# One plain block instead of two, fourteen pairs of column blocks by another form of seven products, and sums of h made while tiles arrive

## The chip, the cores and the metric

One Trainium2 chip. The same program runs on 8 cores, each with 1024 of the 8192 rows of x (its tokens) and with all of the weight matrix, so the cores share nothing but memory. The metric is the device time of the slowest core, in microseconds (us), as the median of several executions. Engines: PE (TensorE, matmuls), DVE (VectorE), ACT (ScalarE), POOL (GpSimd), SP (SyncE, which only issues DMAs here).

## The reference

With x of 8192 x 4096 and W of 4096 x 4096:

```python
# the attention part runs on arrays of batch 1, where it is x + x: every row's softmax has one entry
x = x + attn(layernorm(x))             # attn(z) = 2 z
x = x + (layernorm(x) @ (aa * tanh(kk * W)).T + bias)
```

So a token's result is a scale s1 and a shift b1 of its own x (its first two terms), plus the product of its normalized row h with the tanh of W, plus the bias.

## The kernel before, in words

**Tiles.** A core holds 8 token tiles (t = 0 to 7) of 128 rows. Each x tile arrives in 4 chunks (SP), DVE makes its statistics (`statistics`, L432) and coefficients (`coefficients`, L442 to L459: a chain of some 17 tiny operations), ACT and POOL normalize two chunks each into `h2b` (L636, L334), PE transposes it by 128x128 blocks (L718), and ACT copies the result into `h2T` (L646), which keeps h transposed for the whole run. Weights arrive as pieces of 512 KB through a ring of 4 buffers (`load_w`, L297), and ACT takes each piece's tanh into bf16 (L628, L684). `ARRIVAL` is the order of x tiles and pieces on SP's queue, `TANH_BEFORE` how many pieces ACT does ahead of each tile.

**Plain blocks.** The first 1024 output columns are two plain blocks of 512: for each tile and block 32 matmuls of 128x512 into a bank (L747), then DVE adds the residual (`evict`, L485) and POOL stores it (`serve`). `tensor_order` writes PE's order by hand: "T" is a chunk's transposes, "U" two matmuls of tile, block and piece, "R" spreads s1 and b1 along the free axis, by 6 matmuls of 512 columns against diagonal matrices that DVE made (L732, `spread`, L560). The matmuls of the second block for tiles 0 to 4 fill PE's time between tiles 5, 6 and 7; those for tiles 5 to 7 follow the last tile.

**Pairs.** The other 3072 columns are 12 pairs (j) of 2 x 128 columns. h is cut in four quarters, `quarter(i, k)`: i the half of the tokens, k the half of the inner dimension; the pair's tanh blocks are B11, B21, B12, B22. Seven products M1 to M7 (Strassen's) give the pair's four output quarters C(i, o), transposed. A product is 16 matmuls of 128x512 (L769) into a bank of its own. DVE makes the sums of h once (`add_tile`, L507), five sums of tanh blocks a pair (`sums`, L528), and 12 reads a pair that add banks into C (`take`, L538 with the bias, L541). POOL loads x transposed into C and scales it (`residual`: C times the s1 row, plus the b1 row, L372 and L376); ACT stores C. The order on each engine is the order of the calls; waits are counts on semaphores.

Of the kernel before, what the change touches and what calls it, by code (L numbers as in the profile page):

```python
# [20 lines left out]
NO = 2  # L21
# [41 lines left out]


def tensor_order():
# [5 lines left out]
    def join(t, ready, filler):  # L71
# [7 lines left out]
        todo.extend(("U", t, 0, q) for q in ready)  # L79

    def products(t):

        todo.extend(("U", t, 0, q) for q in range(PPB))

    def second(p):

        return [("U", t, 1, p) for t in range(EARLY)]

    for p in range(PPB):
        filler = [("U", t, 0, p) for t in joined]  # L90
        if p in JOIN:
            t = len(joined)
            join(t, range(p + 1) if t < 5 else [], filler)
# [3 lines left out]
    products(5)  # L97
    for p in range(3):
        todo += second(p)
    join(6, [], second(3))  # L100
    products(6)
    for p in range(4, 6):
        todo += second(p)
    join(7, [], second(6))
    products(7)
    for p in range(7, PPB):
        todo += second(p)
        if p in (9, 13):
# [7 lines left out]
def build_nc():  # L116
# [64 lines left out]
    ones = sb("ones", [128, 128], BF16)  # L181
# [27 lines left out]
    QUARTERS = [(0, 1), (0, 0), (1, 1), (1, 0)]  # L209
# [118 lines left out]
    def _(gpsimd):  # L328
# [21 lines left out]
        for t in range(NT):  # L350
            normalize(t)
# [464 lines left out]
```

## Time and profile before

| | us |
|---|---|
| runs | 470.60, 470.55, 469.57: median 470.55 |
| profiled execution, span of the slowest core (2) | 469.1 |
| spans of the eight cores | 462.4 to 469.1 |
| PE busy | 433.2 (92%) |
| DVE busy | 321.2 (68%) |
| ACT, POOL busy | 193.8, 209.7 |
| mean DMA rate | 247 GB/s |

The median of the runs lies 1.45 us above the span of the profiled execution. Times in the views are counted from the span's start. A matmul's row shows its whole latency, so durations of matmuls overlap; their pace is read from starts. In a timeline a row is: start, length, engine, line, operation, out<-in, shape, count, and in brackets the engine's idle time just before and what ended it.

### The profile page before, as it was taken

Reading aid. Unit: us, or ns where it says so; the run is one execution under the profiler, and the core shown is the slowest. Engines: PE = TensorE matmul, PEld = TensorE weight load, DVE = VectorE, ACT = ScalarE, POOL = GpSimd, SP = SyncE. Lnnn points to the kernel's source line nnn. Section 1 sums busy time; section 2 is a strip of 40 time slices with the busy share of each in tenths; the row PEclk is TensorE's granted clock in tenths of the full one; section 3 lists DMA queues with packets and bytes.
Section 4 is the critical chain, followed back from the end, with each engine's and each line's share of the span. In section 5 each row is a group of like instructions: output and inputs, shape, how many; then the busy total and the mean of one; then the engine's idle time right before and its main releaser. Section 6 shows DMA issues by size and latency. Waiting matters only on the chain.

```text
span 469.1 us, 7171 instructions; the slowest of 8 cores (462.4 to 469.1 us)
## 1 busy us (share of the span) xinstructions
PE 433.2 (92%) x2250; PEld 207.7 (44%) x2250; DVE 321.2 (68%) x475; ACT 193.8 (41%) x181; POOL 209.7 (45%) x188
## 2 busy tenths in 40 slices
PE   1656698999999999889999999999999999999997
PEld 1633344544444444334444444444444444444444
DVE  1788678587543999999785847465666666677552
ACT  0487768737824423134424242423333333333000
POOL 0222102222440953646747475658482838385300
PEclk9869999999999999999999999999999999999999
DMA  7999999975999719469997979696969495966101
GB/s 176 313 297 301 314 339 287 303 228 171 287 304 319 292 67 313 187 199 314 311 329 208 326 210 324 195 312 217 309 211 343 163 317 195 329 205 250 68 23 68
DMA packets 36469, 116.39 MB, mean 248 GB/s; under 512 B 4816, under 2 KB 5072, under 8 KB 36432
## 3 DMA queue, kind: packets, MB, share of 16 engines
q1 hardware_dynamic: 23472, 84.43, 57.1%
q0 software_dynamic: 5760, 18.88, 12.3%
q10 hardware_dynamic: 7200, 12.62, 7.3%
q8 instruction: 19, 0.31, 0.3%
q14 instruction: 18, 0.15, 0.2%
HBM read 99.14 MB, written 16.78 MB: 247 GB/s over the span
## 4 chain that ended last, share of the span: by engine, by line
PE 69%; DMA 12%; DVE 7%; DVEq 7%; issue 2%; SPq 2%; ACT 2%; ACTq 0%
PE acc L769 55%; PE acc L747 11%; DMA wr<-wpieces 8%; DMA early<-x 4%; DVEq L483 3%; PE acc L718 2%; SPq L291 1%; DVE h2T L507 1%; DVEq L524 1%; DVEq L536 1%; DVE early L507 1%; DVE late L507 1%; DVE late L472 1%; PE acc L732 1%; DVE early L528 1%
## 5 line engine op out<-in xcount | busy, mean ns | idle before, releaser
L684 ACT ACTIVATE late<-wr,consts_sb 128x1024 bf16<-128x1024 f32 x48 | 53.2, 1143 | 99.2 <-PE acc L769 40.8
L684 ACT ACTIVATE early<-wr,consts_sb 128x1024 bf16<-128x1024 f32 x48 | 53.6, 1144 | 83.1 <-PE acc L769 37.0
L769 PE MATMUL acc<-h2T,late 128*128 128x512 bf16 (+1 forms) x400 | 85.0, 370 | 1.3 <-DVE late L528 1.3
L769 PE MATMUL acc<-h2T,early 128*128 128x512 bf16 x384 | 84.8, 379 | 0.0
L747 PE MATMUL acc<-early,h2T 128*128 128x512 bf16 x256 | 59.8, 382 | 5.5 <-ACT early L628 5.4
L769 PEld LDWEIGHTS acc<-h2T,late 128*128 128x128 bf16 x400 | 39.0, 98 | 45.8 <-issue 2.3
L769 PEld LDWEIGHTS acc<-h2T,early 128*128 128x128 bf16 x384 | 37.6, 98 | 45.3
L747 PE MATMUL acc<-late,h2T 128*128 128x512 bf16 x256 | 57.0, 379 | 0.0
L541 DVE SCALAR_TENSOR_TENSOR early<-acc,early 128x512 f32<-128x512 f32 x48 | 33.2, 692 | 32.8 <-PE acc L769 29.3
L541 DVE SCALAR_TENSOR_TENSOR late<-acc,late 128x512 f32<-128x512 f32 x48 | 33.2, 692 | 31.6 <-PE acc L769 28.2
L372 POOL TENSOR_TENSOR early<-early 128x512 f32<-128x512 f32 x24 | 36.6, 1525 | 37.2 <-DMA early<-xt 24.8
L334 POOL TENSOR_SCALAR early<-early,cf 128x1024 bf16<-128x1024 f32 x12 | 17.4, 1458 | 73.7 <-DVE cf L459 73.7
L528 DVE TENSOR_TENSOR early<-early 128x2048 bf16<-128x2048 bf16 x30 | 47.0, 1565 | 2.2 <-ACT early L684 0.4
L372 POOL TENSOR_TENSOR late<-late,early 128x512 f32<-128x512 f32 x24 | 35.5, 1479 | 28.8 <-DMA late<-xt 23.5
L528 DVE TENSOR_TENSOR late<-late 128x2048 bf16<-128x2048 bf16 x30 | 44.0, 1467 | 2.7 <-ACT late L684 1.1
L769 PE MATMUL acc<-early 128*128 128x512 bf16 x192 | 43.4, 379 | 0.0
L769 PE MATMUL acc<-early,late 128*128 128x512 bf16 x192 | 43.4, 379 | 0.0
L376 POOL TENSOR_TENSOR early<-early 128x512 f32<-128x512 f32 x24 | 38.8, 1615 | 3.4
L747 PEld LDWEIGHTS acc<-early,h2T 128*128 128x128 bf16 x256 | 24.2, 99 | 34.3 <-issue 9.1
L376 POOL TENSOR_TENSOR late<-late,early 128x512 f32<-128x512 f32 x24 | 37.1, 1545 | 3.4
L432 DVE BATCH_NORM_STATS2 stats<-early 128x6 f32<-128x512 f32 x48 | 29.5, 681 | 11.8 <-DMA early<-x 11.2
L747 PEld LDWEIGHTS acc<-late,h2T 128*128 128x128 bf16 x256 | 24.8, 98 | 28.8
(59 smaller groups left out, 431.8 us busy)
## 6 DMA issues: line engine op xcount, KB each, us to landing
wr<-wpieces SPq DMA_DIRECT2D x128, 512.0 KB, 7.8
early<-x SPq DMA_DIRECT2D x24, 512.0 KB, 13.8
early<-xt POOLq DMA_DIRECT2D x24, 256.0 KB, 7.3
late<-xt POOLq DMA_DIRECT2D x24, 256.0 KB, 7.1
yt<-early ACTq DMA_DIRECT2D x24, 256.0 KB, 6.1
yt<-late ACTq DMA_DIRECT2D x23, 256.0 KB, 6.0
h2T<-x SPq DMA_DIRECT2D x8, 512.0 KB, 18.6
y<-late POOLq DMA_DIRECT2D x16, 256.0 KB, 7.2
```

The costliest lines, as they stand in the source:

```text
L334: gpsimd.tensor_scalar(h2b[:, c * CW:(c + 1) * CW], x_of[t][:, c * CW:(c + 1) * CW], cf[t % 2][:, 0:1], cf[t % 2][:, 1:2], ALU.mult, ALU.a ...
L372: gpsimd.tensor_tensor(c, c, srow[:, cols], ALU.mult).then_inc(s_sx, 1)
L376: gpsimd.tensor_tensor(c, c, brow[:, cols], ALU.add).then_inc(s_bs[q], 1)
L432: vector.bn_stats(stats[:, 6 * k:6 * k + 6], x_of[t][:, 512 * k:512 * (k + 1)])
L483: vector.drain()
L507: vector.tensor_tensor(out[:, i, :], a[:, i, :], b[:, i, :], op)
L528: vector.tensor_tensor(slot[out, p], slot[a, p], slot[b, p], op).then_inc(s_wc, 1)
L541: vector.scalar_tensor_tensor(c, bank, float(sign), c, ALU.mult, ALU.add).then_inc(s_rd, 1)
L684: scalar.activation(slot[b, j % 2][:, k * PW:(k + 1) * PW], wr[w % RING][:, :], AF.Tanh, bias=0.0, scale=kk[:, :]).then_inc(s_wt, 1)
L718: mm = tensor.transpose(ptr[i % 2][:, q * 128:(q + 1) * 128], h2b[:, c * CW + q * 128:c * CW + (q + 1) * 128], ident[:, :])
L747: mm = tensor.matmul(acc[bank_of[t, ot]][:, :], h2T[:, t * D + k * 128:t * D + (k + 1) * 128], wp[ot % 2][:, k * 512:(k + 1) * 512], start ...
L769: mm = tensor.matmul(acc[bank][:, 128 * cols.start:128 * cols.stop], slot[b, j % 2][:, k * 128:(k + 1) * 128], a[:, cols, k * 128:(k + 1) ...
```

## The change

One plain block of 512 columns is left (`NO = 1`), so 14 pairs instead of 12. The pairs use another form of seven products, P1 to P7 (Winograd's), in which products are summed in the banks: chain X of P1, P6, P7, P4, chain Z of P5, P3, and P2 alone (Y). DVE reads a chain's bank between its products (`TAKE`, `BEFORE`), so there are 7 reads and 4 sums of tanh blocks a pair. The orders of products, reads and sums are written out by three functions. The last pair's P4 goes to two banks of its own, by halves.

```diff
-NO = 2
+NO = 1
-           ("x", 4), ("w", 3), ("x", 5), ("w", 4), ("x", 6), ("w", 3), ("x", 7), ("b", 1)]
-TANH_BEFORE = [1, 4, 7, 10, 13, 16, 20, 26]
+           ("x", 4), ("w", 3), ("x", 5), ("w", 3), ("x", 6), ("w", 2), ("x", 7)]
+TANH_BEFORE = [1, 4, 7, 10, 13, 16, 16, 16]
...
+TAKE = {"r1": ("P1", (0, 0), True), "r2": ("P5", (1, 1), True), "r3": ("P6", (0, 1), True),
+        "r4": ("P2", (0, 0), False), "r5": ("P7", (1, 1), False), "r6": ("P3", (0, 1), False),
+        "r7": ("P4", (1, 0), True), "r8": ("P7", (1, 0), True)}
+BEFORE = {"P6": "r1", "P7": "r3", "P4": "r5", "P3": "r2"}
...
+    for j in range(NP - 1):
+        todo.append((j, "P1"))
+        if j > 0:
+            todo.append((j - 1, "P4"))
+        todo += [(j, m) for m in ("P2", "P5", "P6", "P3", "P7")]
...
-    products(5)
...
+    todo += units(5)[:12]
+    join(6, units(5)[12:])
+    todo += units(6)[:12]
+    join(7, units(6)[12:])
+    todo += units(7)[:6] + [("R", 0)] + units(7)[6:12] + [("R", 1)] + units(7)[12:]
...
+    A_OF = {"P1": (quarter(0, 0), 0), "P2": (quarter(0, 1), 0), "P3": (tiles(sS4), 3), "P4": (quarter(1, 1), 0),
+            "P5": (tiles(sS1), 1), "P6": (tiles(sS2), 2), "P7": (quarter(1, 0), 4)}
+    B_OF = {"P1": ("B11", "B11"), "P2": ("B21", "B21"), "P3": ("B22", "B22"), "P4": ("T2", "T4"),
+            "P5": ("T1", "T1"), "P6": ("T2", "T2"), "P7": ("B12", "T3")}
...
+        def early_sums(i):
+            wait_transposed(vector, 4 + i, NCH - 1)
+            op = add_tile(i, tiles(sS1), quarter(1, 0), quarter(1, 1), ALU.add)
...
+            op = add_tile(i, tiles(sS2), tiles(sS1), quarter(0, 0), ALU.subtract)
...
+            if t >= 5:
+                early_sums(t - 5)
+        evict(5)
+        evict(6)
+        early_sums(3)
...
+        sums(0, ["T1", "T2"])
         evict(7)
+        take(0, ["r1"])
         vector.wait_ge(s_grp, NG)
         for i in range(4):
+            op = add_tile(i, tiles(sS4), quarter(0, 1), tiles(sS2), ALU.subtract)
+        op.then_inc(s_sa, 1)
+        take(0, ["r4"])
+        sums(0, ["T3"])
+        take(0, ["r2"])
+        for i in range(4):
+            op = add_tile(i, quarter(1, 0), quarter(0, 0), quarter(1, 0), ALU.subtract)
+        op.then_inc(s_sa, 1)
+        take(0, ["r3"])
...
+            if t == 7:
+                wait_x_left(scalar, 6)
+                pair_block(0, "B11")
             normalize(t)
...
-                        mm = tensor.matmul(acc[6 + i][:, :], ones[:, :], diag[:, n:n + 512],
+                            mm = tensor.matmul(acc[6 + i][:, 128 * t:128 * (t + 1)],
+                                               sab3[k][:, n:n + 1].to_broadcast([128, 128]), ident[:, :],
...
+            if m == FIRST[v]:
+                kind, n = pfree[j, v]
+                tensor.wait_ge({"ev": s_ev, "rc": s_rc, "rd": s_rd}[kind], n)
+            else:
+                tensor.wait_ge(s_rd, nth_read[j, BEFORE[m]])
```

PE around tiles 5, 6 and 7. Before (L718 transposes, L747 plain matmuls; `late` is the second block's tanh, `early` the first's):

```order
L747 MATMUL acc<-early,h2T 128x512 x34
L747 MATMUL acc<-late,h2T 128x512 x30
L718 MATMUL acc<-consts_sb,early 128x128 x16
L747 MATMUL acc<-late,h2T 128x512 x4
L718 MATMUL acc<-consts_sb,early 128x128 x8
L747 MATMUL acc<-late,h2T 128x512 x4
L718 MATMUL acc<-consts_sb,early 128x128 x8
L747 MATMUL acc<-late,h2T 128x512 x2
L747 MATMUL acc<-early,h2T 128x512 x32
L747 MATMUL acc<-late,h2T 128x512 x20
L718 MATMUL acc<-consts_sb,early 128x128 x16
```

The 64 matmuls ahead of tile 6's first transposes and the 54 between its last and tile 7's become 26 and 24, as the second block's are gone and tile 5's own are spread over both sides. Now (L731 transposes, L762 plain matmuls):

```order
L762 MATMUL acc<-wp,h2T 128x512 x26
L731 MATMUL acc<-consts_sb,h2b 128x128 x16
L762 MATMUL acc<-wp,h2T 128x512 x4
L731 MATMUL acc<-consts_sb,h2b 128x128 x8
L762 MATMUL acc<-wp,h2T 128x512 x4
L731 MATMUL acc<-consts_sb,h2b 128x128 x8
L762 MATMUL acc<-wp,h2T 128x512 x24
L731 MATMUL acc<-consts_sb,h2b 128x128 x16
```

After tile 7's transposes PE then has 40 plain matmuls and the 48 small ones of "R" before the first product.

DVE between the coefficients of tile 6 and the statistics of tile 7, before (L472 the residual's first part, L485 an eviction):

```order
L459 TENSOR_SCALAR cf<-cf,mv 128x1
L472 SCALAR_TENSOR_TENSOR late<-early,sab,late 128x512
L485 SCALAR_TENSOR_TENSOR late<-acc,sab,late 128x512
L432 BN_STATS stats<-early 128x6 x8
L434 BN_AGGR mv<-stats 128x2
```

Two half sums of h (L504, names `sS`) now stand where the eviction stood; the eviction moved behind tile 7. Now:

```order
L475 TENSOR_SCALAR cf<-cf,mv 128x1
L481 SCALAR_TENSOR_TENSOR yb<-xa,sab,yb 128x512
L504 TENSOR_TENSOR sS<-h2T 128x2048
L504 TENSOR_TENSOR sS<-sS,h2T 128x2048
L448 BN_STATS stats<-xb 128x6 x8
L450 BN_AGGR mv<-stats 128x2
```

DVE in the first pair, before (L507 sums of h, L528 sums of tanh blocks, L538 and L541 reads of banks):

```order
L507 TENSOR_TENSOR h2T<-h2T 128x2048
L507 TENSOR_TENSOR late<-h2T 128x2048 x4
L541 SCALAR_TENSOR_TENSOR early<-acc,early 128x512 x2
L528 TENSOR_TENSOR early<-early 128x2048
L538 SCALAR_TENSOR_TENSOR early<-acc,bcol,early 128x512
L541 SCALAR_TENSOR_TENSOR early<-acc,early 128x512 x3
L528 TENSOR_TENSOR late<-late 128x2048 x2
```

All sums of h stand ahead of the first read. Now eight operations of them lie between reads (L488 the last eviction, L560 sums of tanh blocks, L504 sums of h, L572 and L575 reads of banks):

```order
L560 TENSOR_TENSOR h2b<-xa,h2b 128x2048
L488 SCALAR_TENSOR_TENSOR yb<-acc,sab,yb 128x512
L572 SCALAR_TENSOR_TENSOR xb<-acc,bcol,xb 128x512
L504 TENSOR_TENSOR wp<-h2T,sS 128x2048 x4
L575 TENSOR_TENSOR xb<-acc,xb 128x512
L560 TENSOR_TENSOR xa<-xa 128x2048
L572 SCALAR_TENSOR_TENSOR xb<-acc,bcol,xb 128x512
L504 TENSOR_TENSOR h2T<-h2T 128x2048 x4
L572 SCALAR_TENSOR_TENSOR xb<-acc,bcol,xb 128x512
```

These are T2, evict(7), r1, the four operations of S4, r4, T3, r2, the four that turn `quarter(1, 0)` into its difference, and r3: PE's P3 waits for S4 and r2, its P7 for the difference, T3 and r3.

## Rows read from the trace of the kernel before

**Rows 1.** Spans and granted clock of cores.

```profile
core 2: 469.1 us, clock 0.985
core 3: 462.4 us, clock 0.978
```

**Rows 2.** Chain that ended last, core 2: start, length, what.

```profile
206.84 259.21 PE acc L769 x1216
```

**Rows 3.** Timeline of PE, core 2, the products' beginning.

```profile
172.63 3.62 PE L769 MATMUL acc<-early 128*128 128x512 bf16 x16
...
194.83 3.61 PE L769 MATMUL acc<-late,early 128*128 128x512 bf16 x16 [1.31 <-DVE early L528]
...
206.84 3.61 PE L769 MATMUL acc<-h2T,late 128*128 128x512 bf16 x16 [1.33 <-DVE late L528]
```

**Rows 4.** Windows of core 2: stretch, then PE, PEld, DVE, ACT, POOL busy, clock, DMA.

```profile
320.00:360.00 40.00, 40.00 (x187) 18.12 (x186) 25.67 (x29) 17.72 (x16) 23.58 (x21) 1.00 0.81 261
```

**Rows 5.** Timeline of PE, core 2, tiles 5 to 7.

```profile
85.16 1.06 PE L718 MATMUL acc<-consts_sb,early 128*128 128x128 bf16 x16
86.06 1.03 PE L747 MATMUL acc<-early,h2T 128*128 128x512 bf16 x4
...
88.78 6.42 PE L747 MATMUL acc<-early,h2T 128*128 128x512 bf16 x29
...
102.91 1.20 PE L718 MATMUL acc<-consts_sb,early 128*128 128x128 bf16 x16 [0.16 <-issue]
...
107.02 7.07 PE L747 MATMUL acc<-early,h2T 128*128 128x512 bf16 x32
...
118.89 1.05 PE L718 MATMUL acc<-consts_sb,early 128*128 128x128 bf16 x16 [0.49 <-ACT early L636]
```

**Rows 6.** Timeline of DVE, core 2, around tiles 6 and 7.

```profile
86.77 0.75 DVE L485 SCALAR_TENSOR_TENSOR late<-acc,sab,late 128x512 f32<-128x512 f32 x1 [4.57 <-PE acc L747]
...
91.09 4.83 DVE L432 BATCH_NORM_STATS2 stats<-early 128x6 f32<-128x512 f32 x8
...
102.36 0.75 DVE L485 SCALAR_TENSOR_TENSOR late<-acc,sab,late 128x512 f32<-128x512 f32 x1 [0.17 <-issue]
103.03 4.83 DVE L432 BATCH_NORM_STATS2 stats<-early 128x6 f32<-128x512 f32 x8
```

**Rows 7.** Timeline of ACT, core 2, normalizing tiles 6 and 7.

```profile
101.42 2.37 ACT L636 ACTIVATE early<-early,cf 128x1024 bf16<-128x1024 f32 x2 [7.21 <-DVE cf L459]
...
117.41 2.36 ACT L636 ACTIVATE early<-early,cf 128x1024 bf16<-128x1024 f32 x2
```

**Rows 8.** Timeline of POOL, core 2, normalizing tiles 6 and 7.

```profile
101.50 2.93 POOL L334 TENSOR_SCALAR early<-early,cf 128x1024 bf16<-128x1024 f32 x2 [17.06 <-DVE cf L459]
113.79 2.95 POOL L334 TENSOR_SCALAR early<-early,cf 128x1024 bf16<-128x1024 f32 x2 [9.36 <-DVE cf L459]
```

**Rows 9.** Timeline of DVE, core 2: sums of h.

```profile
130.84 4.62 DVE L507 TENSOR_TENSOR early<-h2T 128x2048 bf16<-128x2048 bf16 x4
...
156.01 8.02 DVE L507 TENSOR_TENSOR h2T<-h2T 128x2048 bf16<-128x2048 bf16 x4
```

**Rows 10.** Timeline of POOL, core 2: residual operations, the first beside the second row above.

```profile
156.28 2.25 POOL L372 TENSOR_TENSOR early<-early 128x512 f32<-128x512 f32 x1
...
305.86 1.27 POOL L372 TENSOR_TENSOR early<-early 128x512 f32<-128x512 f32 x1 [4.19 <-DMA early<-xt]
```

**Rows 11.** Timeline of PE, core 2, waits for tiles in the first 60 us.

```profile
32.67 1.86 PE L718 MATMUL acc<-consts_sb,early 128*128 128x128 bf16 x16 [2.54 <-ACT early L636]
...
45.28 1.17 PE L718 MATMUL acc<-consts_sb,early 128*128 128x128 bf16 x16 [2.15 <-ACT early L636]
```

**Rows 12.** Windows of core 2, PE alone: stretch, length, busy, granted clock, DMA.

```profile
32.00:33.00 1.00, 0.33 (x4) 0.50 1.00 225
...
36.00:37.00 1.00, 1.00 (x12) 0.53 0.99 295
```

**Rows 13.** Groups of instructions: weight loads of products, with the mean of one.

```profile
L769 PEld LDWEIGHTS acc<-h2T,late 128*128 128x128 bf16 x400 | 39.0, 98 | 45.8 <-issue 2.3
```

More of the change, by code:

```diff
@@ L69, in tensor_order, with units, join @@
     joined = []
-    def join(t, ready, filler):
+    def units(t):
+        return [("U", t, q) for q in range(PPB)]
+    def join(t, filler):
         todo.extend([("T", t, 0), ("T", t, 1)])
@@ L78, in join @@
         todo.extend(filler[4:])
[L79 to L87, printed above, removed]
     for p in range(PPB):
-        filler = [("U", t, 0, p) for t in joined]
+        filler = [("U", t, p) for t in joined]
         if p in JOIN:
             t = len(joined)
-            join(t, range(p + 1) if t < 5 else [], filler)
+            join(t, filler)
+            if t < 5:
+                todo += [("U", t, q) for q in range(p + 1)]
             joined.append(t)
@@ L578, in _ @@
[L578 to L587 removed]
+                    vector.tensor_tensor(c, bank[:, :], c, ALU.add).then_inc(s_rd, 1)
+        sums(0, ["T1", "T2"])
@@ new lines, in _ @@
+            op = add_tile(i, tiles(sS4), quarter(0, 1), tiles(sS2), ALU.subtract)
+        op.then_inc(s_sa, 1)
+        take(0, ["r4"])
[3 more added lines that the diff above has]
+            op = add_tile(i, quarter(1, 0), quarter(0, 0), quarter(1, 0), ALU.subtract)
+        op.then_inc(s_sa, 1)
+        take(0, ["r3"])
+        sums(0, ["T4"])
+        take(0, ["r6", "r5"])
+        sums(1, ["T1", "T2", "T3"])
+        for j in range(1, NP):
+            more = j + 1 < NP
+            take(j, ["r1"])
+            if more:
+                sums(j + 1, ["T1"])
+            take(j - 1, ["r7"])
+            if more:
+                sums(j + 1, ["T2"])
+                take(j, ["r4"])
+                sums(j + 1, ["T3"])
+                take(j, ["r2", "r3"])
+            else:
+                take(j, ["r2", "r3"])
+            sums(j, ["T4"])
+            take(j, ["r6", "r5"] if more else ["r4", "r5", "r8", "r6"])
@@ L621, in _, with tanh_piece @@
+        j = NP - 1
+        vector.drain()
+        for half in range(2):
+            vector.wait_ge(s_mm, nth_product[LAST] + half)
+            cols = slice(256 * half, 256 * half + 256)
+            c = C(j, (1, 0))[:, cols]
+            vector.tensor_tensor(c, acc[last_banks[half][0]][:, cols], c, ALU.add).then_inc(s_rd, 1)
     @block.scalar
     def _(scalar):
-        def tanh_piece(w):
-            ot, p = divmod(w, PPB)
-            if p == 0 and ot >= 2:
-                scalar.wait_ge(s_grp, last_of[ot - 2] + 1)
+        def tanh_piece(w, out):
@@ new lines, in _ @@
+        pair_block(1, "B11")
+        pair_block(1, "B21")
+        for j in range(NP):
+            if j > 0:
+                store(j - 1, (1, 1), "r5")
+            if j + 1 < NP:
+                pair_block(j + 1, "B12")
+                pair_block(j + 1, "B22")
+            if j > 0:
+                store(j - 1, (1, 0), "r7")
+            if j + 1 < NP:
+                store(j, (0, 0), "r4")
+            if j + 2 < NP:
+                pair_block(j + 2, "B11")
+                pair_block(j + 2, "B21")
+            if j + 1 < NP:
+                store(j, (0, 1), "r6")
@@ L773, in _ @@
                     mm.then_inc(s_mm, 1)
+                continue
+            if m == FIRST[v]:
+                kind, n = pfree[j, v]
+                tensor.wait_ge({"ev": s_ev, "rc": s_rc, "rd": s_rd}[kind], n)
+            else:
+                tensor.wait_ge(s_rd, nth_read[j, BEFORE[m]])
+            for k in range(16):
+                mm = tensor.matmul(acc[pbank[j, v]][:, :], slot[b, j % 2][:, k * 128:(k + 1) * 128],
+                                   a[:, :, k * 128:(k + 1) * 128],
+                                   start=(k == 0 and m == FIRST[v]), stop=(k == 15),
+                                   skip_group_check=(m != FIRST[v]))
```

508 lines of the change are left out of this document (216 added, 292 removed).

## The prediction

> **What bounds the kernel now.** I read the spans first: the metric is the slowest core's, core 2's 469.1 us, and its clock is near full [rows 1]. Next the chain that ended last: its end is one stretch of 259.21 us of products on PE, nothing else [rows 2]. A window inside it shows PE busy in all 40 us at clock 1.00, DVE in 25.7, POOL in 23.6 [rows 4]: in the pairs PE alone sets the time. The reader should take the pace of a product from starts, not from lengths: the tenth product starts at 206.84 and the 84th ends at 466.05, so 75 products take 259.21 us, **3.456 us each**, 0.216 us a matmul. The first starts at 172.63; nine products would take 31.1 us and take 34.2, so the first two pairs lose 3.1 us, in two waits for DVE [rows 3]. What lies behind the last product (read, store) is 469.1 - 466.05 = 3.05 us. So the span is 172.63 + 84 x 3.456 + 3.1 + 3.05 = 469.1.
>
> The question is then when the first product can start. In the tiles' stage, PE reaches tile 6 at 102.75 and starts it at 102.91, with 0.16 us idle [rows 5]; its coefficients came at 101.4, when ACT and POOL begin to normalize [rows 7, 8]. So PE and DVE arrive together there: PE had 64 matmuls of the second block to do meanwhile. DVE got there by a chain of its own: five evictions, the first of which waited for PE until 86.77, statistics of tile 6 from 91.09, coefficients to 101.4 [rows 6].
>
> **What the change takes from PE.** Products: 98 x 3.456 = 338.7 us, for 290.3 before: +48.4. Plain matmuls: 256 fewer, -55.3. Net 6.9 us less work. R has 48 matmuls of 128 columns for 12 of 512 (2.6 us). No row shows a weight load from one repeated column. If it pairs like a transpose (16 in 0.90 us between 85.16 and 86.06, 0.056 each [rows 5]), R takes 2.7 us; if the load of 98 ns [rows 13] were not overlapped at all, 48 x 0.154 = 7.4. I take 2.7, as transposes load weights too. Summing in a bank that DVE reads between is not in the trace; its matmuls are the same in shape, so I take the same pace, with a wait for a read (0.75 us) per product as the upper end and no gain below. Program order puts another product between each of those pairs, so I take none.
>
> **What it takes from PE's cover.** Tile 6: up to 88.78 the orders agree. Then PE has 26 plain matmuls (5.6 us), is done at 94.4 and waits until 102.9, as before: the chain on DVE is unchanged there (the half sums of tile 4, two operations, fit into the 4.57 us in which DVE waited for PE ahead of 86.77 [rows 6]). That is 8.5 us idle. The granted clock was at half from 32.67 to 36.95 after an idle time of 2.54 us [rows 11, 12], while 2.15 us cost nothing, so tile 6 runs at half speed for 4.3 us; this is hidden, because PE waits again for tile 7.
>
> Tile 7: on DVE two half sums replace one eviction ahead of its statistics. One alone takes 4.62 / 4 = 1.16 us, one beside POOL's reads 8.02 / 4 = 2.0 [rows 9]. The first falls beside POOL's normalizing of tile 6 (101.5 to 104.4 [rows 8]), so 2.0 + 1.16 + 0.15 = 3.3 us for 0.7: statistics start at 105.6, not 103.03, and coefficients come 2.6 later, at 116.4. Before, ACT held tile 7 until 117.41 with tanh pieces, long after POOL had begun at 113.79 [rows 7, 8]; now only two pieces stand there, done by then. From the start of normalizing to the first transpose is 102.91 - 101.42 = 1.5 us: **tile 7 starts at 117.9**, 1.0 sooner than before. PE has been idle since about 114, so it is at half clock again.
>
> From there to the first product: tile 7's transposes with 8 matmuls 3.7 us (the stretch 102.91 to 107.02 less two matmuls [rows 5]), 32 matmuls 6.9, R 2.7, half clock 4.3 / 2 = 2.15 (0 if the clock holds). **First product: 133.35** (131.2 warm), against 172.63: -39.3.
>
> **The first pair.** Before, all sums of h were made ahead of the first read. Now PE's P3 and P7 stand behind this sequence on DVE, after T2 and the last eviction: r1, four operations of S4, r4, T3, r2, four for the difference, r3. With S the start of P1, r1 can't end before S + 4.6 (P1 and 0.75 for the read, with hand-over); T2 waits for the last pieces of B22, so I put S + 5.5. From when the rows of s1 and b1 are copied (about S - 0.6), POOL runs seven residuals in a row, which read two tensors each. In the trace exactly this pairing cost 2.0 us a half sum, and POOL's operation 2.25 for 1.27 [rows 9, 10]. So: S4 8.0, r4 0.85, T3 2.1, r2 0.85, the difference 8.0, r3 0.85 gives S + 26.2. PE, having done P1, P2, P5, P6 (13.8) and P3, would be at P7 at S + 17.3; it starts at about S + 26.3: **9.0 us** lost, and as PE idles over 3 us on both sides of P3, P7 runs at half clock too: 2.15. Alone, without POOL in the way, the sequence ends at S + 17.8: 0.6 lost. I take 9.0 + 2.15 = 11.15, since the row with POOL beside it is the same pairing, and keep 0.6 as the lower end.
>
> **What costs nothing.** In a later pair DVE has 7 reads and 4 sums where it had 12 and 5, in PE's 24.2 us; it had slack before [rows 4]. P3 follows P5 by one product, so r2 has 3.5 us for an operation of 0.75. ACT takes as many pieces as before (128). POOL's second-block stores and reloads go, and eight more residuals come; if POOL fell behind, r1 would wait, but it has a whole pair of lead. Fewer pieces ahead of tile 7 let DMA rest, but DVE sets tiles 6 and 7.
>
> **The sum.** 133.35 + 338.7 + 11.15 + 3.05 = **486.25** of span against 469.1. The median of the runs lay 1.45 above the traced span, so **487.7 us**, 3.6% slower. A difference of 0.3% (1.4 us) is about what a measurement of this kernel can tell from none.
>
> **A rule of the Trainium skill weighed.** The row says a half sum beside POOL takes 2.0 us [rows 9]. The page "SBUF — State Buffer", section "Who interferes with whom", says that a VectorE instruction with two inputs in SBUF and a GpSimd instruction that reads SBUF exclude each other for the whole instruction, not by sharing a rate. By that rule a half sum might wait for a whole operation of POOL each time. The trace's 2.0 is less than that, so I stay with the row.
>
> **Rivals.**
> - *POOL is not in the way* (it is late, or the two interleave better): first pair 0.6, so 477.1; with a warm tile 7, 475.0. For it: outside busy stretches a half sum took 1.16. Against: the same pairing in rows 9 and 10, and seven residuals queued. Chance 0.20.
> - *Each half sum waits out a whole POOL operation*: 1.16 + 1.27 = 2.43 for 2.0 in nine operations, +3.9: 491.6. Against: 8.02 for four. R's loads not overlapped (+4.7) would land near. Together 0.09.
> - *Every pair waits*: the chained banks cost PE one wait a pair, of the size in rows 3 (1.3 us): 13 x 1.3 = 17, so 505. For it: each product of a chain waits for a read, and DVE's order mixes reads with sums that wait for ACT and for weights. Against: 3.5 us and more between. Chance 0.08.
> - *Faster*: tiles 6 and 7 come as soon as PE is free, because two pieces fewer cross DMA ahead of tile 7, and PE closes tiles 0 to 4 sooner, which starts DVE's chain sooner. Then from 88.8 PE has 5.6 + 3.7 + 5.2 + 3.7 + 6.9 + 2.7 = 27.8 us of work, the first product starts at 116.6 and the time is 116.6 + 338.7 + 0.6 + 3.05 + 1.45 = 460.4. The point that decides: first product plus the first pair's loss below 127.4. Against: the first piece that is dropped follows tile 5's loads, and PE's and DVE's work up to 88.8 is unchanged. Chance 0.06.
> - Something between that ends within 0.3%: 0.02.
>
> **Numbers.** The forecast has 0.55. The range 475 to 492 takes in the first two rivals with it, 0.84 of the chance. Slower 0.92, same 0.02, faster 0.06.
>
> **What would show it.** Right: tile 6's first transposes near 103 after some 8 us of idle PE, tile 7's near 118, half clock in windows after both; the first product near 133; on DVE, L504's groups of four near 8 us; PE idle before P3 and P7 of the first pair, for DVE; afterwards 3.456 us a product to the end. Wrong: a first product before 127, no wait of PE in the first pair, or waits in each later one.

## The result, and the profile after

The change made the kernel slower: the median is 489.5 us for 470.6 us of the kernel before, run beside it, ratio 1.0405 (95% interval 1.0382 to 1.0428). The forecast was 487.7 us. (A few single executions were disturbed, one of the change at 562.72 us among them; they are left out of every ratio here.)

The spans by core, of the slowest, which is core 2 again, and of the fastest:

```profile
core 2: 488.0 us, clock 0.957
...
core 6: 477.2 us, clock 0.957
```

The timeline of PE on core 2 from the end of the common part (start, length, operation, and in brackets the idle time ahead of it with what ended it) answers to [rows 3, 5]:

```profile
90.41 5.78 PE L762 MATMUL acc<-wp,h2T 128*128 128x512 bf16 x26
104.55 1.01 PE L731 MATMUL acc<-consts_sb,h2b 128*128 128x128 bf16 x8 [8.36 <-ACT h2b L646]
...
118.97 1.87 PE L731 MATMUL acc<-consts_sb,h2b 128*128 128x128 bf16 x16 [3.29 <-ACT h2b L646]
...
126.57 1.50 PE L746 MATMUL acc<-consts_sb,sab 128*128 128x128 bf16 x24
127.91 2.75 PE L762 MATMUL acc<-wp,h2T 128*128 128x512 bf16 x12
...
133.57 7.07 PE L796 MATMUL acc<-h2T,xa 128*128 128x512 bf16 x32
...
153.32 5.04 PE L796 MATMUL acc<-wp,xa 128*128 128x512 bf16 x16 [5.78 <-DVE xb L572]
162.14 5.30 PE L796 MATMUL acc<-h2T,xa 128*128 128x512 bf16 x16 [3.78 <-DVE xb L572]
167.28 3.62 PE L796 MATMUL acc<-h2T,wp 128*128 128x512 bf16 x16
```

Read it from the top. After 26 plain matmuls PE has nothing to do for 8.36 us, until tile 6 is normalized; it waits again 3.29 us for tile 7. The 24 matmuls of half of R (the spreading of s1 and b1) take 127.91 - 126.57 = 1.34 us, 0.056 each. The first product starts at 133.57. P3 and P7 (at 153.32 and 162.14) wait for DVE's reads. From then on nothing waits on the path, as the chain that ended last shows (the first line shown is the last piece of B22, which landed at 127.40 + 9.14 = 136.54):

```profile
127.40 9.14 DMA wr<-wpieces
...
162.14 319.55 PE acc L796 x1472
481.70 3.51 PE acc L785 x32
```

The seventh product starts at 167.28 and the last, number 98, at 481.70: 91 products in 314.42 us, 3.455 us each. So the span is 133.57 + 98 x 3.455 + the first pair's loss (167.28 - 133.57 - 6 x 3.455 = 12.98) + 2.85 behind the products' work = 488.0. From the seventh product to the end all eight cores take 320.7 us; they differ only ahead of it.

DVE on core 2, around tile 7 and in the first pair, answers to [rows 6, 9]:

```profile
105.03 1.98 DVE L504 TENSOR_TENSOR sS<-sS,h2T 128x2048 bf16<-128x2048 bf16 x1
106.94 4.83 DVE L448 BATCH_NORM_STATS2 stats<-xb 128x6 f32<-128x512 f32 x8
...
137.92 1.96 DVE L560 TENSOR_TENSOR h2b<-xa,h2b 128x2048 bf16<-128x2048 bf16 x1 [5.64 <-ACT xa L622]
...
140.88 0.75 DVE L572 SCALAR_TENSOR_TENSOR xb<-acc,bcol,xb 128x512 f32<-128x512 f32 x1
141.55 8.57 DVE L504 TENSOR_TENSOR wp<-h2T,sS 128x2048 bf16<-128x2048 bf16 x4
...
153.09 8.06 DVE L504 TENSOR_TENSOR h2T<-h2T 128x2048 bf16<-128x2048 bf16 x4
161.25 0.75 DVE L572 SCALAR_TENSOR_TENSOR xb<-acc,bcol,xb 128x512 f32<-128x512 f32 x1
```

The row at 137.92 is T2, which waited for ACT's tanh of B22; behind it come r1 (140.88), the four operations of S4, the four of the difference, and r3 (161.25).

POOL on core 2, normalizing tiles 6 and 7 and one residual operation during S4, answers to [rows 8, 10]:

```profile
103.13 4.95 POOL L363 TENSOR_SCALAR h2b<-xa,cf 128x1024 bf16<-128x1024 f32 x2 [14.72 <-DVE cf L475]
...
117.58 2.36 POOL L363 TENSOR_SCALAR h2b<-xb,cf 128x1024 bf16<-128x1024 f32 x2 [6.68 <-DVE cf L475]
...
146.80 2.24 POOL L386 TENSOR_TENSOR yb<-yb,xb 128x512 f32<-128x512 f32 x1
149.19 2.07 POOL L390 TENSOR_TENSOR yb<-yb,xb 128x512 f32<-128x512 f32 x1
```

Windows of core 2 (stretch, length, busy time of PE, PEld, DVE, ACT, POOL, then granted clock, DMA share, GB/s); the last one answers to [rows 4]:

```profile
99.00:101.00 2.00, 0.00 (x0) 0.00 (x0) 1.45 (x9) 0.00 (x0) 0.00 (x0) 0.50 0.00 0
107.00:108.00 1.00, 1.00 (x5) 0.44 (x4) 1.00 (x3) 0.70 (x1) 1.00 (x1) 0.50 0.00 0
120.00:121.00 1.00, 1.00 (x9) 0.78 (x8) 0.96 (x3) 0.93 (x2) 0.00 (x0) 0.50 0.12 16
...
122.00:123.00 1.00, 1.00 (x12) 0.70 (x11) 0.93 (x2) 0.08 (x2) 1.00 (x3) 0.95 0.21 12
...
320.00:360.00 40.00, 40.00 (x187) 18.09 (x185) 17.48 (x19) 13.23 (x12) 22.43 (x20) 1.00 0.93 255
```

On this core the clock is at half (0.50, 1.2 GHz) behind both waits for a tile. Behind the wait for tile 7 that holds for four of the eight cores only: cores 1, 2, 4 and 7, which had waited 2.48 to 3.29 us, took 14.60 to 14.77 us from tile 7 to the first product, and cores 0, 3, 5 and 6, which had waited 1.95 to 2.31 us, took 13.26. In the pairs PE is still busy in all 40 us; DVE has only 17.5 us to do there for 25.7. The change unloaded an engine that was not the bound.

### The profile page after: what moved, and what is told of

It reads as the page before. It is cut to its first block, busy times and chain, and to the rows that moved or that the text cites. A ratio compares the mean times of both kernels' runs of the same rounds, so it can differ in the third digit from the quotient of the medians.

```text
span 488.0 us, 7186 instructions; the slowest of 8 cores (477.2 to 488.0 us)
## 1 busy us (share of the span) xinstructions
PE 435.7 (89%) x2254; PEld 211.9 (43%) x2254; DVE 260.5 (53%) x402; ACT 193.5 (40%) x181; POOL 227.8 (47%) x196
## 3 DMA queue, kind: packets, MB, share of 16 engines
q0 software_dynamic: 5120, 16.78, 13.3%
## 4 chain that ended last, share of the span: by engine, by line
PE 73%; DVE 9%; DMA 8%; DVEq 3%; ACT 2%; issue 2%; SPq 0%; ACTq 0%
PE acc L796 65%; PE acc L762 5%; DMA h2T<-x 4%; DVE stats L448 2%; DMA xa<-x 2%; PE acc L731 2%; DMA wr<-wpieces 2%; DVE wp L504 1%; DVE h2T L504 1%; DVEq L570 1%; ACT h2b L646 1%; DVEq L449 1%; PE acc L785 1%; ACT xa L622 1%; ACT wp L622 0%
## 5 line engine op out<-in xcount | busy, mean ns | idle before, releaser
L622 ACT ACTIVATE wp<-wr,consts_sb 128x1024 bf16<-128x1024 f32 x72 | 79.6, 1143 | 106.3 <-DVE yb L575 58.0
L622 ACT ACTIVATE xa<-wr,consts_sb 128x1024 bf16<-128x1024 f32 x56 | 61.0, 1140 | 90.8 <-DVE xb L575 49.5
L796 PE MATMUL acc<-h2T,xa 128*128 128x512 bf16 x336 | 77.5, 385 | 3.8 <-DVE xb L572 3.8
L796 PE MATMUL acc<-h2T,wp 128*128 128x512 bf16 x336 | 75.8, 379 | 0.0
L762 PE MATMUL acc<-wp,h2T 128*128 128x512 bf16 x256 | 64.2, 399 | 6.6 <-ACT wp L622 6.5
L386 POOL TENSOR_TENSOR yb<-yb,xb 128x512 f32<-128x512 f32 x28 | 43.1, 1541 | 29.1 <-DMA yb<-xt 29.0
L386 POOL TENSOR_TENSOR xb<-xb 128x512 f32<-128x512 f32 x28 | 38.2, 1364 | 35.7 <-DMA xb<-xt 30.4
L796 PEld LDWEIGHTS acc<-h2T,xa 128*128 128x128 bf16 x336 | 33.2, 99 | 44.9 <-issue 6.4
L572 DVE SCALAR_TENSOR_TENSOR yb<-acc,bcol,yb 128x512 f32<-128x512 f32 x28 | 21.0, 751 | 54.3 <-PE acc L796 54.1
L796 PE MATMUL acc<-sS,h2b 128*128 128x512 bf16 x224 | 49.5, 379 | 0.0
L796 PE MATMUL acc<-sS,yb 128*128 128x512 bf16 x224 | 49.5, 379 | 0.0
L572 DVE SCALAR_TENSOR_TENSOR xb<-acc,bcol,xb 128x512 f32<-128x512 f32 x28 | 21.0, 751 | 49.7 <-PE acc L796 49.3
L390 POOL TENSOR_TENSOR yb<-yb,xb 128x512 f32<-128x512 f32 x28 | 43.8, 1562 | 4.0
L731 PE MATMUL acc<-consts_sb,h2b 128*128 128x128 bf16 x256 | 23.7, 259 | 23.0 <-ACT h2b L646 21.8
L390 POOL TENSOR_TENSOR xb<-xb 128x512 f32<-128x512 f32 x28 | 41.1, 1466 | 4.0
L762 PEld LDWEIGHTS acc<-wp,h2T 128*128 128x128 bf16 x256 | 24.9, 102 | 34.4 <-issue 12.0
L731 PEld LDWEIGHTS acc<-consts_sb,h2b 128*128 128x128 bf16 x256 | 20.6, 118 | 31.6 <-issue 29.7
L575 DVE TENSOR_TENSOR yb<-acc,yb 128x512 f32<-128x512 f32 x21 | 14.5, 692 | 36.5 <-PE acc L796 36.5
L575 DVE TENSOR_TENSOR xb<-acc,xb 128x512 f32<-128x512 f32 x21 | 14.5, 692 | 35.5 <-PE acc L796 35.4
## 6 DMA issues: line engine op xcount, KB each, us to landing
xa<-x SPq DMA_DIRECT2D x12, 512.0 KB, 12.8
```

The lines of the kernel that those rows point to most:

```text
L386: gpsimd.tensor_tensor(c, c, srow[:, cols], ALU.mult).then_inc(s_sx, 1)
L390: gpsimd.tensor_tensor(c, c, brow[:, cols], ALU.add).then_inc(s_bs[q], 1)
L572: vector.scalar_tensor_tensor(c, bank[:, :], bcol[:, 2 * j + q[1]:2 * j + q[1] + 1], c, ALU.add, ALU.add).then_inc(s_rd, 1)
L575: vector.tensor_tensor(c, bank[:, :], c, ALU.add).then_inc(s_rd, 1)
L622: scalar.activation(out, wr[w % RING][:, :], AF.Tanh, bias=0.0, scale=kk[:, :]).then_inc(s_wt, 1)
L731: mm = tensor.transpose(ptr[i % 2][:, q * 128:(q + 1) * 128], h2b[:, c * CW + q * 128:c * CW + (q + 1) * 128], ident[:, :])
```

## The experiments

**1. POOL's residuals out of the way.** The theory: half of the first pair's sequence on DVE is slow only because POOL works beside it.

```diff
         serve(7)
+        gpsimd.wait_ge(s_sa, 4)
         residual(0, C21)
```

> POOL does the residuals of the first pair's quarters (0,0), (1,1) and (0,1) as before and then waits until DVE has made the last sum of h; nothing else is changed. Theory: half sums beside POOL's reads cost 2.0 us for 1.16, and the first pair pays this in sequence. Then S4's four operations take 4.7 to 5.5 us (8.57 in the changed kernel), the difference's four 4.7 (8.06), PE starts P7 of the first pair some 6.5 to 7 us sooner after the first product, P7 perhaps at full clock (1.7 more): time 480 to 483, about 1.020 to 1.028 of the kernel before. Rival (the first pair waits for the weights of B22 and for the order on DVE, POOL is not in the way): groups of four stay near 8 us, time within 1.5 us of the change's 489.5 (1.040). Rival 2: POOL's residuals, now later, make reads of the second pair wait: the gain is given back there.

Measured: 480.55 us, ratio 1.0214 (1.0167 to 1.0261). T2 and DVE's two groups of four, core 6, of this run:

```profile
138.31 1.23 DVE L561 TENSOR_TENSOR h2b<-xa,h2b 128x2048 bf16<-128x2048 bf16 x1 [7.63 <-ACT xa L623]
...
141.21 4.62 DVE L505 TENSOR_TENSOR wp<-h2T,sS 128x2048 bf16<-128x2048 bf16 x4
...
148.69 4.62 DVE L505 TENSOR_TENSOR h2T<-h2T 128x2048 bf16<-128x2048 bf16 x4
```

PE of the same core:

```profile
131.97 7.07 PE L797 MATMUL acc<-h2T,xa 128*128 128x512 bf16 x32
...
148.92 5.18 PE L797 MATMUL acc<-wp,xa 128*128 128x512 bf16 x16 [2.98 <-ACT wp L623]
...
157.75 3.62 PE L797 MATMUL acc<-h2T,wp 128*128 128x512 bf16 x16
```

The 8.57 and 8.06 us became 4.62 each. The products started at 131.97 and the seventh at 157.75, so the pair lost 157.75 - 131.97 - 6 x 3.455 = 5.05 us instead of 12.98; over all cores it lost 4.0 to 5.1 us for 11.2 to 15.1 in the change. So POOL beside DVE was worth some 7.9 us of the pair's loss, shown by taking it away. What is left is P3's wait of 2.98 us and, behind it, P3 at the lower clock. P3 waits for r2, which ended on DVE at 148.77 (the row names an ACT piece that ended at the same time and that P3 does not use); r2 is late since T2 at the head of the sequence waits 7.63 us for ACT's tanh of B22.

**2. S4 ahead of T2 and r1**, into the time in which DVE waits for B22.

```diff
-        sums(0, ["T1", "T2"])
+        sums(0, ["T1"])
         evict(7)
-        vector.wait_ge(s_bc, 16)
-        take(0, ["r1"])
         vector.wait_ge(s_grp, NG)
...
         op.then_inc(s_sa, 1)
+        sums(0, ["T2"])
+        vector.wait_ge(s_bc, 16)
+        take(0, ["r1"])
         take(0, ["r4"])
```

> DVE makes S4 of the first pair ahead of T2, right after the last eviction, in the time in which it stood waiting for B22's tanh; POOL as in the change. Theory: what is lost in the first pair is DVE's sequence behind that wait, so 5 us sooner at P7 (from 28.6 us behind the first product to some 23.5), groups of four still near 8 us: time 484 to 486, 1.029 to 1.033 of the kernel before. Rival (weights are late in the first pair): T2 and r1 stay where they are, the rest behind them moves by the 8.6 us of S4, so P7 is 8 us sooner: time 480 to 482. Rival (POOL alone): nothing, 489.

Measured: 486.19 us, ratio 1.0315 (1.0275 to 1.0356). PE, core 7, the fourth product (P6):

```profile
143.97 5.30 PE L797 MATMUL acc<-sS,h2b 128*128 128x512 bf16 x16 [2.39 <-DVE xb L572]
```

S4 took 8.77 us beside POOL and now held r1, for which P6 waits. P7 started 25.4 us behind the first product on every core, for 27.0 to 30.7 in the change. So the order alone gains 3 to 4 us of the 19, as the theory had it for the time; the rival by which POOL alone matters is out. POOL beside DVE costs more than the order does, and it eats part of what the order gains.

**3. Evictions behind the coefficients.** Tile 6's coefficients stood behind five evictions on DVE.

```diff
-            if t == 6:
-                for i in range(5):
-                    evict(i)
             statistics(t)
...
             coefficients(t)
+            if t == 6:
+                evict(0)
+                evict(1)
             if t == 7:
+                for i in range(2, 5):
+                    evict(i)
                 split_coefficients()
```

(POOL's stores of those five move behind its normalizing of tile 7.)

> The evictions of tiles 0 to 4 move on DVE from ahead of tile 6's statistics to behind its coefficients (two) and behind tile 7's (three), their stores on POOL behind the normalizing of tile 7. Theory (DVE's chain sets tiles 6 and 7): tile 6's first transposes come 5 us sooner, near 99 for 104.5, tile 7's 2 to 4 us sooner, the first product too: time 485.5 to 487.5, 1.032 to 1.036 of the kernel before. Rival (the arrival of x sets them): tile 6 waits for x's chunks, at most 1 us sooner, time 488.5 to 489.5.

Measured: 486.97 us, ratio 1.0341 (1.0294 to 1.0387). PE, core 0:

```profile
126.80 7.07 PE L797 MATMUL acc<-h2T,xa 128*128 128x512 bf16 x32
...
150.06 5.02 PE L797 MATMUL acc<-wp,xa 128*128 128x512 bf16 x16 [8.78 <-DVE xb L573]
```

DVE of the same core, T2 of the first pair:

```profile
134.11 1.65 DVE L561 TENSOR_TENSOR h2b<-xa,h2b 128x2048 bf16<-128x2048 bf16 x1 [8.60 <-ACT xa L623]
```

Cores differ in when tile 5 comes, so count from its first transposes, 82.91 here and 86.80 on core 2 of the change: the first product starts 43.9 us behind them for 46.8, 2.9 us gained. Tile 6 follows tile 5 by 13.2 us for 17.75, but tile 7 follows tile 6 by 16.0 for 14.4. The seventh product started at 164.23, so the pair lost 16.7 us on this core, 3.7 more. B22's last piece lands no sooner: counted from tile 5 it is 49.8 us behind in both runs, and T2 waited 8.60 us for ACT's tanh of it. This compares the slowest core of each run; as a mean of the eight cores, 3.1 us are gained ahead of the first product and the pair loses 14.1 us for 12.6.

**4. The sums made as tiles arrive, moved behind tile 7.** This undoes one part of the change.

```diff
-            if t >= 5:
-                early_sums(t - 5)
+            if t == 7:
+                for i in range(3):
+                    early_sums(i)
```

> The sums of h for tiles 4 and 5 (of the eight operations that the change makes while tiles arrive, the first four) are made behind tile 7's coefficients instead of ahead of tile 6's and tile 7's statistics; this undoes that part of the change. Theory: two of them cost tile 7 3.2 us ahead of its statistics, so tile 7 starts 11.2 us behind tile 6 for 14.4, PE has no idle time in between and stays at full clock: first product 3 to 5 us sooner, time 484.5 to 487, 1.030 to 1.035. Rival (they fill idle time of DVE and cost nothing, tile 7 waits for ACT or for x): tile 7 at the same time, 489; or the sums, now late, hold P5 and P6 of the first pair: 490 to 493.

Measured: ratio 1.0265 (1.0208 to 1.0322), from two runs, 482.9 and 483.3 us; better than expected. PE, core 6:

```profile
102.97 1.87 PE L732 MATMUL acc<-consts_sb,h2b 128*128 128x128 bf16 x16 [8.36 <-ACT h2b L647]
...
114.21 1.05 PE L732 MATMUL acc<-consts_sb,h2b 128*128 128x128 bf16 x16 [0.94 <-ACT h2b L647]
...
127.47 7.07 PE L797 MATMUL acc<-h2T,xa 128*128 128x512 bf16 x32
```

Tile 7 follows tile 6 by 11.24 us instead of 14.42, the 3.2 us of the two half sums; its wait shrinks to 0.94 us, and with that the half clock behind it goes: from tile 7 to the first product it takes 13.26 us on all eight cores, where four cores of the change took 14.60 to 14.77. The pair's loss is about what it was (12.8 us on this core). POOL's normalizing of tile 6, 4.95 us in the change, took 2.94 us here without a half sum beside it.

**5. Experiments 1, 3 and 4 together.**

> The three edits of the first, third and fourth run together: POOL waits in the first pair, the evictions of tiles 0 to 4 and the first sums of h stand behind the statistics of tiles 6 and 7. Theory: they act on two separate losses (the wait for tiles 6 and 7, and the first pair) and on DVE's chain in two separate places, so they add up. Tile 6 near 97 and tile 7 some 11 us behind it, first product near 121 (133.6 in the change), P7 of the first pair some 22 us behind it as in the first run: time 468 to 472, about the kernel before (0.995 to 1.004). Rival (what is saved ahead is lost in the first pair, since its weights then come too late): first product near 121, but the first pair loses 8 us or more: 473 to 477.

Measured: 471.04 us, ratio 1.0000 (0.9978 to 1.0023): the kernel before, to 0.2%. PE, core 7:

```profile
107.14 1.87 PE L734 MATMUL acc<-consts_sb,h2b 128*128 128x128 bf16 x16 [3.80 <-ACT h2b L649]
...
121.65 7.07 PE L799 MATMUL acc<-h2T,xa 128*128 128x512 bf16 x32
...
138.97 3.61 PE L799 MATMUL acc<-wp,xa 128*128 128x512 bf16 x16 [3.35 <-DVE xb L575]
144.35 3.61 PE L799 MATMUL acc<-h2T,xa 128*128 128x512 bf16 x16 [1.77 <-DVE xb L575]
```

The wait for tile 6 is gone. From tile 5 (85.17) to the first product it takes 36.5 us for 46.8, and the first pair, whose seventh product starts at 147.80, loses 5.4 us for 13.0: 10.3 + 7.6 = 17.9 of the 19 us. With these three places mended the changed kernel is as fast as the one before. Alone, the edits took 0.019, 0.006 and 0.014 off the ratio of 1.0405; together they took 0.0405, so they add up, as the theory had it.

**6. And experiment 2 on top.**

> As the run with three edits, and S4 ahead of T2 on DVE as in the second run. Theory: 1 to 3 us better than without it, as DVE's wait for B22's tanh is used: 466 to 470, 0.990 to 0.999 of the kernel before. Rival (beside POOL's first residuals S4 takes 8 us and holds T2, r1 and with them P6, as in the second run): nothing or up to 2 us worse.

Measured: 471.97 us, ratio 1.0031 (1.0010 to 1.0052). The rival held: POOL's first residuals still ran beside S4 (8.01 us, at 124.40 on core 7), and P6 waited 3.40 us for r1.

**7. The old form of seven products, with one plain block.** Is it the form or the cover that costs? This is the kernel before with the plain block for 512 columns only, 14 pairs, its tables of arrival and joins as in the change, and the old products, reads and sums.

```diff
-NO = 2
+NO = 1
...
-    for ot in range(1, NO):
-        for t in range(EARLY if ot == 1 else 0, NT):
-            todo += [("U", t, ot, p) for p in range(PPB)]
```

> The kernel before with one plain block and 14 pairs in its own form of seven products (the second block and its stores and evictions left out, arrivals, pieces ahead of tiles and the order on PE up to the first product as in the change, sums of h behind the last tile as before, the blocks' buffers of even and odd pairs exchanged). Theory: the loss comes from the second block, which was the cover for tiles 6 and 7 and for DVE's 20 operations on h, not from the new form: first product's possible start 129 to 132, then 15 to 25 us lost in the first pair, for 11 to 13 in the change: time 487 to 502, 1.035 to 1.065. Rival (the banks that are read between products, or the smaller number of reads in the first pair, cost the time): the old form does better than the change, 474 to 484.

Measured: 514.35 us, ratio 1.0927 (1.0879 to 1.0975): the direction was right, the size was not. DVE, core 4, ahead of tile 7's statistics, and later one group of the sums of h:

```profile
110.29 0.75 DVE L463 SCALAR_TENSOR_TENSOR late<-acc,sab,late 128x512 f32<-128x512 f32 x1 [6.52 <-PE acc L716]
110.96 4.83 DVE L410 BATCH_NORM_STATS2 stats<-early 128x6 f32<-128x512 f32 x8
...
154.92 8.64 DVE L485 TENSOR_TENSOR early<-h2T 128x2048 bf16<-128x2048 bf16 x4 [0.19 <-issue]
```

PE of the same core:

```profile
123.13 1.86 PE L687 MATMUL acc<-consts_sb,early 128*128 128x128 bf16 x16 [7.33 <-ACT early L604]
...
137.56 2.72 PE L701 MATMUL acc<-early,ones 128*128 128x512 bf16 x6 [6.48 <-DVE early L538]
...
155.12 6.39 PE L738 MATMUL acc<-early,late 128*128 128x512 bf16 x16 [9.16 <-ACT early L651]
172.16 9.86 PE L738 MATMUL acc<-h2T,late 128*128 128x512 bf16 x32 [10.65 <-DVE late L506]
```

Four waits came out: tile 5's eviction, which waits for PE, now stands ahead of tile 7's statistics; R waits for the diagonals; the first product waits 9.16 us for ACT's tanh, since ACT had stood 7.41 us before R's copies; the second product waits for sums that DVE makes all at once, partly beside POOL (8.64 us for a group of four). So the loss comes with the block that was taken away, with either form of products. Which form is the better one without that block is not shown: this is one arrangement of the old form, and some of its waits could be moved.

**8. PE kept busy ahead of tiles 6 and 7** by 140 and 60 matmuls of 128 columns, whose results nobody reads.

```diff
+                if c == 0 and t >= 6:
+                    tensor.wait_ge(s_ev, bank_free[t])
+                    for _ in range({6: 140, 7: 60}[t]):
+                        tensor.matmul(acc[bank_of[t]][:, 0:128], ident[:, :], ident[:, :], start=True, stop=True)
                 wait_normalized(tensor, t, c)
```

> The change with 140 matmuls of 128 columns on PE ahead of tile 6's transposes and 60 ahead of tile 7's, into the banks that those tiles' products take later; they fill most of PE's idle time there and compute nothing that is used. Theory: PE's clock is full in windows from 95 to 135; tile 6's change of clock is hidden, tile 7's transposes and first matmuls take 3.7 us for 5.2, first product 1.3 to 2 us sooner behind tile 7: time 487.3 to 488.3, 1.035 to 1.038. Rival (the clock costs nothing there, since ACT's copies of the transposed tile set the pace): 489 to 490.

Measured: 486.57 us, ratio 1.0340 (1.0295 to 1.0385). On core 4 tile 7 started at 116.06 and the first product at 129.32: 13.26 us, for 14.77 on the same core of the change and 14.60 on core 2. All eight cores took 13.2 to 13.3 us, so the half clock behind tile 7 is worth 1.3 to 1.5 us on the cores that had it. The median fell by more (2.9 us); the two intervals touch.

**9 and 10. Towards a version that beats both.** Experiment 5, with eviction 1 and tile 6's start of the residual (first_base) also behind tile 7's coefficients, R after 2 and 6 of tile 7's plain matmuls, and POOL's first three residuals ahead of its store of tile 5; 10 has S4 first besides.

```diff
             if t == 7:
+                evict(1)
                 split_coefficients()
+                for i in range(2, 5):
+                    evict(i)
+                first_base(6)
...
-    todo += units(7)[:6] + [("R", 0)] + units(7)[6:12] + [("R", 1)] + units(7)[12:]
+    todo += units(7)[:2] + [("R", 0)] + units(7)[2:6] + [("R", 1)] + units(7)[6:]
```

> As e5_three, and four things more: eviction 1 and tile 6's start of the residual stand behind tile 7's coefficients on DVE; s1's and b1's rows are made by PE after 2 and 6 of tile 7's sixteen plain matmuls instead of after 6 and 12; POOL makes pair 0's first three residuals before it waits for eviction 5, so beside the half sums of tiles 4 to 6 and not beside S4. Theory (what e5 still loses is 3.8 us ahead of tile 7 with half clock behind it, and 3.35 + 1.77 us ahead of P3 and P7): tile 7 starts about 2.2 us sooner, at 105, S4 takes 4.6 to 5.5 instead of 7.5, P3 waits under 2 us and P7 under 1; 464 to 468, ratio 0.986 to 0.995. Rival (the half sums beside POOL only move the loss to T1, T2 and r1, or B22's pieces hold T2 as before): tile 7 sooner, but P3 and P7 wait as in e5 or longer; 468 to 471, ratio 0.995 to 1.0.

> As e9_rows_early, and S4 stands ahead of T2 and of P1's read on DVE. In e6 that order cost time, because S4 took 8.0 us beside POOL and held T2. Theory: with POOL's residuals out of the way S4 takes about 4.6 and fills the time in which DVE waits for B22's last piece, so it is 0.5 to 3 us faster than e9; 462 to 467. Rival: T2 isn't held by B22 any longer, or S4 still takes 7 to 8 us, and P6 waits: as e9 or up to 2 us slower.

Measured: 477.46 us, ratio 1.0159 (1.0134 to 1.0185), and 477.32, ratio 1.0146 (1.0126 to 1.0167). Neither came near its theory, for a reason neither had; the second was as fast as the first, as its rival had it. ACT, core 1 of the first:

```profile
110.27 2.19 ACT L626 ACTIVATE xa<-wr,consts_sb 128x1024 bf16<-128x1024 f32 x2 [9.86 <-DVE yb L481]
112.36 2.36 ACT L650 ACTIVATE h2b<-xb,cf 128x1024 bf16<-128x1024 f32 x2
```

ACT's first tanh pieces of pair 0 go over tile 6's x, so they wait for first_base(6), and they stand ahead of tile 7's normalizing: tile 7 came at 113.84, not 105. The first pair did gain: in the first of the two it lost 2.4 us on every core, for 4.4 to 5.6 in experiment 5, though S4 still took 6.73 us beside POOL.

**11 and 12. That mended**: first_base(6) back in its place, ACT's copies of R's rows ahead of B21 and B12; 12 also has 36 unused matmuls ahead of tile 7.

```diff
+        copy_rows(0)
+        copy_rows(1)
         pair_block(0, "B21")
-        copy_rows(0)
         pair_block(0, "B12")
-        copy_rows(1)
         pair_block(0, "B22")
```

> As e9_rows_early with two things mended. In e9 tile 6's start of the residual on DVE, moved behind tile 7, held ACT: its first two tanh pieces of pair 0 go over tile 6's part of xa, wait for that operation (9.86 us) and stand ahead of tile 7's normalizing, so tile 7 came at 113.84 for 107.14. It is put back behind tile 6's coefficients; eviction 1 stays late. And ACT copies all rows of s1 and b1 before its pieces of B21 and B12, where in e9 POOL got the last row at 127.6, after its wait of 9.69 us for ACT, and so made its residuals beside S4 (6.73 us) again. Theory: tile 7 at about 106.2 (0.9 sooner than e5), first product at 119.5 to 121, S4 4.6 to 5.5, P3 and P7 wait under 2 us together: 464 to 468, ratio 0.986 to 0.995. Rival (the half sums beside POOL or later tanh pieces hold T1, T2 and r1 instead): first product near 120.5, but the first pair loses as much as in e5; 469 to 471.5, ratio 0.997 to 1.003.

> As e11_rows_act, and PE makes 36 matmuls of 128 columns, whose result nobody reads, ahead of tile 7's transposes (about 2.0 us of the idle time there). Theory: tile 7's transposes and the first matmuls run at the full clock, so 0.5 to 1.5 us faster than e11. Rival: the idle time left there costs no clock, or the time is lost again at P3, which waits for DVE: the same as e11 within 0.5 us.

Measured: ratio 1.0058 (1.0033 to 1.0084; single runs 471.3 to 477.5 us) and 1.0051 (1.0030 to 1.0071). Both theories missed: what was gained ahead of the first product was lost behind it, as the rivals had it, and run 11 lies above its rival's range too. PE of run 11 (in the run of 477.5 us), core 6, P3 of the first pair and P3 of the second:

```profile
140.10 5.30 PE L799 MATMUL acc<-wp,xa 128*128 128x512 bf16 x16 [3.87 <-DVE xb L575]
...
169.87 0.59 PE L799 MATMUL acc<-wp 128*128 128x512 bf16 x1 [3.50 <-DVE yb L575]
```

POOL's residuals now ran beside T1 and T2 (2.12 us each for 1.23) instead of beside S4 (4.62 us), and r1 was late by what S4 had saved. In the second pair, on this core, r2 waited on DVE behind the third pair's T2, which waited for ACT's tanh. Run 12 kept the full clock behind tile 7 on all eight cores (13.26 us to the first product), and its first pair lost 7.2 to 8.1 us, for 5.3 to 7.9 in run 11. No run beat the kernel before; whether the weights' pieces could be had sooner was not tried.

## Why the prediction was right

It was right in sign, size and mechanism: 486.25 us of span forecast, 488.0 measured. The first product's time came out closer than its parts, and that was partly luck. By its steps:

- **Tile 6** with 8.5 us of idle PE: 8.36. It stood at 104.55 for 102.9 because tile 5 began later on this core in this execution (86.80 for 85.16); from tile 5 to tile 6 it is 17.75 us in both kernels, so DVE's chain was unchanged there, as forecast.
- **Tile 7**, two half sums (2.0 + 1.16 us) ahead of its statistics: 1.22 + 1.98. It followed tile 6 by 14.42 us for 15.0 forecast. Experiment 4 shows the term by itself.
- **From tile 7 to the first product**: 14.60 us for 15.45. Without the half clock the forecast has 13.3, and the four cores that kept the full clock took 13.26, so R (0.056 us a matmul) and the rest were as taken. The half clock cost 1.34 on this core, not 2.15: it lasted from 118.97 to about 122, some 3.1 us, for the 4.3 of the row taken for it [rows 11, 12]. Only half of the cores had it at all, the ones that had waited longer; but in run 11 core 3 waited 3.05 us and kept the full clock, so the length of the wait alone does not decide it.
- **The first product**: 133.57 for 133.35. Tile 5's later start (+1.64), tile 7 (-0.58) and the half clock (-0.85) nearly cancel. That is luck: tile 5's start lies anywhere from 78.4 to 86.8 us over the cores.
- **98 products** at 3.455 us for 3.456; chaining in banks that DVE reads between cost no pace, and no later pair waited. The rival that every pair waits is out.
- **The first pair**: 12.98 us for 11.15, the term that was furthest off. "I put S + 5.5" for r1's end was too soon: it ended at 141.63, S + 8.06, since T2 waited 5.64 us for ACT, behind a DMA of B22's last piece that landed at 136.54 (the chain above). T3 gave 0.8 us of that back (1.33 for 2.1). S4 took 8.57 us for 8.0, the difference 8.06 for 8.0; P7 started 28.57 behind S for 26.3, and ran 1.69 us longer at the lower clock, for 2.15.
- **POOL in the way** against the rival that it is not: experiment 1 decides, 4.62 us for 8.57 and 8.06. But the rival's price was too low. With POOL held the pair still lost 4.0 to 5.1 us, not 0.6. The "S + 17.8" does not follow from r1 at S + 5.5: with 4.62 for a group of four and 1.16 for T3 the same sum gives S + 18.45, and T2's wait for B22 comes on top (r1 ended at S + 9.32 in experiment 1).

A half sum (1.16 us alone) and a residual operation (1.27 alone) side by side took 2.0 to 2.1 and 2.07 to 2.24. If they excluded each other wholly, one of each would take 1.16 + 1.27 = 2.43 us; so, as an estimate from these rows, they overlap by about a seventh. The rule that was weighed, of the Trainium skill, page "SBUF — State Buffer", section "Who interferes with whom", calls the port pair that the two share an exclusive lock; here they exclude each other nearly, not wholly, and the trace's 2.0 was the better number for the sum.

Where the expected gain went: the 256 plain matmuls that were taken out are 55.3 us of PE's work, but the first product comes only 172.63 - 133.57 = 39.1 us sooner, because the second block had filled PE's waits for tiles 6 and 7. The 14 more products cost 48.4 us. The block had also given DVE time for all sums of h ahead of the first read; without it the first pair loses 12.98 us, where the first two pairs before lost 3.1. Together, with 0.2 us less behind the last product: -39.1 + 48.4 + 9.9 - 0.2 = 19.0 us, the measured difference of the spans (488.0 - 469.1 = 18.9).

## What to carry to other kernels

Work that an engine can do at any time is worth its own length where the engine would otherwise wait: before taking it out, follow each chain that ran under it (here DVE's evictions and sums) and ask when it ends without it. A row of the trace where two engines already run beside each other prices a new overlap better than either alone. And a step moved out of one queue's way must be followed into the other queues that wait for it, as the two missed versions show.

## What was not expected

- The contention of DVE and POOL goes both ways and holds for normalizing too: POOL's two TENSOR_SCALAR operations took 4.95 us beside a half sum, 2.94 without (experiment 4); PE waited 0.64 us for POOL ahead of tile 6's second quarter.
- A stage that ended sooner met a bound that did not move: experiment 3 gained 3.1 us ahead of the products (mean of the cores), and the first pair lost 1.5 us more, 3.7 on the slowest core, mostly to weights that came no sooner.
- Cores of one run differ by 10.8 us of span (477.2 to 488.0), and 7.6 us of that is there before tile 6: tile 5 started at 79.23 on core 6 and at 86.80 on core 2. Why is not shown. The forecast went by the rows of the slowest core, core 2, which was the slowest again in the profiled execution, but only in two of the four executions that the ratio rests on; for another core the sum would have come out lower.
